# Attention and feed-forward block on Trainium2: the k sum read from its bank, the last exponential and the second m product moved up, output products by halves of the channels

## Chip, cores and metric

One Trainium2 chip, eight cores. Each core runs the same program on its own two sequences of the sixteen. The metric is the device time of the slowest core in microseconds (us), as a median of executions.

## What is computed

Linear attention with exponentials of q and k, a layer norm, then a feed-forward part with weights rounded to -1, 0 and 1, and another layer norm.

```python
q, k, v = proj(Wq, bq), proj(Wk, bk), proj(Wv, bv)   # 16 heads of 16
q_kern = exp(q - max(q, axis=-1)); k_kern = exp(k - max(k, axis=-1))
kv = einsum('bhsd,bhse->bhde', k_kern, v)
k_sum = sum(k_kern, axis=2)
denom = einsum('bhqd,bhd->bhq', q_kern, k_sum) + 1e-06
y = einsum('bhqd,bhde->bhqe', q_kern, kv) / denom[..., None]
x = layernorm(x + y @ Wo.T + bo)
Wq1, Wq2 = quantize(W1), quantize(W2)     # clip(round(W / (mean|W| + 1e-5)), -1, 1)
x = layernorm(x + relu(x @ Wq1.T + b1) @ Wq2.T + b2)
```

x is 16 x 512 x 256 in fp32; W1 and W2 are 1024 x 256 and 256 x 1024.

## The kernel before

Each core has two batches (sequences) b = 0, 1 of 512 tokens, in four tiles j of 128 tokens, and 256 channels in two halves c (or h) of 128. It is written in Bass: every engine has its own program in a fixed order, and semaphores tie them together. All values of the attention part lie in fp32. A matmul in fp32 shows in the trace as two passes.

The attention part of one batch goes as follows. TensorE projects q and k (first_part, second_part). VectorE adds the biases (qk_add, line 580) and takes the maximum of each head (qk_top, 585). POOL subtracts it (qk_less_top, 760), ScalarE takes the exponential (exp_tile, 462), POOL adds the four tiles of k (k_over_tiles, 770). TensorE sums that over tokens with a matrix of ones (k_total), into columns 0 to 255 of bank KV[b] of PSUM; for batch 1 the same product also totals the absolute weights of W1, so it waits for the first sums on ScalarE. It multiplies x by exp(k) (g_half), which ScalarE copies out (gt_out, 495), then Wv by that (kv_product), into columns 256 to 511 of the same bank KV[b].

The v bias enters as bv times the k sum, per channel. Before the change ScalarE copies the k sum out (k_sum_out, 491); VectorE multiplies the copy into exp(q) (q_by_k_sum, 593), reduces (denominators, 600), takes reciprocals (606, 608) and scales exp(q) (q_normalise, 614, four instructions). kv_finish (624, 627) adds bv times the k sum to the product and masks it to the heads. Then TensorE forms m = kv times Wo (m_product; ScalarE's m_out, 500), transposes q (q_transpose, 319; ScalarE's qt_out, 505), and multiplies the two (o_product(b, t), for tiles 2t and 2t+1).

VectorE adds x and the bias of the output (residual1, 647), takes statistics (654, 657), POOL takes the power -1/2 (788), VectorE normalises (669), TensorE transposes the result (x1_transpose, 348), and ffn1 begins. x + bo is made by a DMA that POOL issues (x_plus_bo, 778). Between these ScalarE rounds and clips the weights (sums 469, w_round 476, w_clip 484); weight_scale (638, 641) on VectorE gives it their scale. Line 255 is the helper of every matmul, so its rows are told apart by their tiles: k_tok is k_total, `qk_exp,xs` is g_half, `gt,wvo` is kv_product, `wvo,kv_t` is m_product, `m,q_t` is o_product.

TensorE's order from the second projection on: k_total(0), g_half(0,0), (0,1), (1,0), k_total(1), kv_product(0), g_half(1,1), second_weight_total, q_transpose(0), m_product(0), kv_product(1), o_product(0,0), (0,1), q_transpose(1), m_product(1), o_product(1,0), x1_transpose(0), o_product(1,1), ffn1.

Of the kernel before, what the change touches and what calls it, by code (L numbers as in the profile page):

```python
# [23 lines left out]
def attention_ffn_block(nc, x, lead_q, lead_k, lead_second, rest_second, x_second, w1_t, w2_t, wvo_t, consts, bo_b2, out):  # L24
# [10 lines left out]
    with ExitStack() as ctx:  # L35
# [3 lines left out]
        def per_batch(name, shape, dt=F32):  # L39
            return [sb(f"{name}{b}", shape, dt) for b in range(NB)]  # L40
# [42 lines left out]
        k_sum = per_batch("k_sum", [P, D])  # L83
# [67 lines left out]
        ksum_ready = sem("ksum_ready")  # L151
# [101 lines left out]
        def _(pe):  # L253
# [39 lines left out]
            def kv_product(b):  # L293

                pe.wait_ge(gt_ready, b + 1)
                pe.wait_ge(ksum_ready, b + 1)

                if b == 1:
                    pe.wait_ge(w_scaled, 1)
                pe.wait_ge(s_w["wvo"], 16)  # L300
                for h in range(ND):
                    for c in range(ND):
                        last = mm(ps[:, KV[b], D + h * P:D + (h + 1) * P], wvo[:, 0, c, h * P:(h + 1) * P],
                                  gt[b][:, c, h * P:(h + 1) * P], c == 0, c == ND - 1)
                last.then_inc(kv_done, 1)
# [17 lines left out]
            def o_product(b, t):  # L323

                for j in (2 * t, 2 * t + 1):
                    for c in range(ND):
                        pe.wait_ge(m_ready, ND * b + c + 1)
                        pe.wait_ge(qt_ready, ND * b + c + 1)
                        last = mm(ps[:, O[b][t], (j % 2) * D:(j % 2 + 1) * D],
                                  q_t[b][:, c, j * P:(j + 1) * P], m[b][:, c, :], c == 0, c == ND - 1)  # L330
                last.then_inc(o_done, 1)
# [103 lines left out]
            o_product(0, 0)  # L435
            o_product(0, 1)
            q_transpose(1)
            m_product(1)
# [19 lines left out]
        def _(act):  # L458
# [27 lines left out]
            def k_sum_out(b):  # L486
                act.wait_ge(ksum_done, b + 1)
                if b == 1:

                    act.wait_ge(w_scaled, 1)  # L490
                nc.scalar.copy(k_sum[b][:, :], ps[:, KV[b], 0:D]).then_inc(ksum_ready, 1)
# [48 lines left out]
            k_sum_out(0)  # L540
            exp_tile(1, 2)
            sums(0)
            exp_tile(1, 3)
            gt_out(0)
            sums(1)
            k_sum_out(1)
# [7 lines left out]
            w_round(1, 0)  # L554
            qt_out(1)
            m_out(1)
# [18 lines left out]
        def _(dve):  # L575
# [15 lines left out]
            def q_by_k_sum(b):  # L591
                dve.wait_ge(ksum_ready, b + 1)
                nc.vector.tensor_tensor(qk_sum[:, :, :], qk_exp[b][:, :, 0:D],  # L593
                                        k_sum[b][:, :].unsqueeze(1).to_broadcast([P, NJ, D]),
                                        ALU.mult).then_inc(q_times_ksum, 1)
# [21 lines left out]
            def kv_finish(b):  # L617

                dve.wait_ge(kv_done, b + 1)
                if b == 0:  # L620
                    dve.wait_ge(s_w["consts"], 16)
                for h in range(ND):
                    d = slice(h * P, (h + 1) * P)
                    nc.vector.scalar_tensor_tensor(kv_raw[b][:, d], k_sum[b][:, d], bv_col[:, h:h + 1],  # L624
                                                   ps[:, KV[b], D + h * P:D + (h + 1) * P], ALU.mult, ALU.add).then_inc(kv_biased, 1)
                dve.wait_ge(kv_biased, ND * b + ND)
# [94 lines left out]
            weight_scale(0)  # L721
            kv_finish(0)
            q_by_k_sum(1)
            denominators(1)
            den_reciprocals(1)
            weight_scale(1)
            q_normalise(1)
            kv_finish(1)
# [28 lines left out]
        def _(pool):  # L757
# [89 lines left out]
            k_over_tiles(0, 2)  # L847
            qk_less_top(1, 0)
            k_over_tiles(0, 3)
# [69 lines left out]
```

## Time and profile before

| | |
|---|---|
| median of 2 runs | 78.73 us (78.65 to 78.82) |
| the profiled execution | 79.12 us |
| its span, slowest core, first to last instruction | 77.3 us |
| spans of the eight cores | 76.2 to 77.3 us |
| busy share: TensorE, VectorE, ScalarE, POOL | 91%, 71%, 53%, 57% |

A row of a timeline gives the start, the duration, the engine, the line, the operation with output and inputs, and the count of instructions that it merges; brackets give the idle time of the engine before it and what ended that. The duration of a matmul reaches to the modelled end of its result, so neighbours overlap: the next pass starts earlier than the row's end. PEld is TensorE's load of weights, beside its products.

### The profile page before, as it was taken

What the parts mean: (1) busy time and instruction counts of PE and PEld (TensorE: products, weight loads), DVE (VectorE), ACT (ScalarE), POOL (GpSimd) and SP (SyncE); (2) the same over time, 40 slices, a digit from 0 to 9 for tenths busy, and PEclk for the clock granted to TensorE, in tenths of its full rate; (3) what the DMA queues carried; (4) which work ended last, traced back from release to release, by engine and by line L of the source; (5) the groups of instructions that cost most, each with busy time, mean ns of one, the idle gap of its engine ahead of it and who ended that gap; (6) DMA issues with size and microseconds to landing.
All of it is one profiled execution on the core that took longest, in us unless ns stands there. A gap on an engine that the chain in (4) does not pass through costs nothing.

```text
span 77.3 us, 1130 instructions; the slowest of 8 cores (76.2 to 77.3 us)
## 1 busy us (share of the span) xinstructions
PE 70.7 (91%) x382; PEld 59.1 (76%) x382; DVE 55.0 (71%) x115; ACT 40.9 (53%) x62; POOL 44.4 (57%) x64
## 2 busy tenths in 40 slices
PE   6999799999999699999999999999999999999600
PEld 6978436564788499989678888888889999999500
DVE  0000069999889989999899999999898007995640
ACT  6000003344499979997919499899771000366310
POOL 3000008899999915402574077859818999888420
PEclk9999999999999999999999999999999999999999
DMA  0998999999871059790000000000000999502821
GB/s 20 211 208 261 292 321 246 327 330 223 230 288 67 0 86 178 105 175 6 4 0 0 0 8 0 0 4 0 0 0 0 138 164 172 81 0 95 312 68 68
DMA packets 4854, 9.07 MB, mean 117 GB/s; under 512 B 368, under 2 KB 3056, under 8 KB 4848
## 3 DMA queue, kind: packets, MB, share of 16 engines
q1 hardware_dynamic: 2736, 6.90, 30.4%
q0 software_dynamic: 2112, 2.10, 18.9%
q8 instruction: 3, 0.05, 0.3%
q14 instruction: 3, 0.02, 0.1%
HBM read 5.85 MB, written 1.05 MB: 89 GB/s over the span
## 4 chain that ended last, share of the span: by engine, by line
PE 42%; DVE 21%; POOL 14%; DMA 10%; issue 6%; SPq 2%; POOLq 1%; DVEq 0%
PE ps L255 40%; DMA rest_sb<-rest_second 10%; POOL k_tok L770 7%; POOL qk_pre L760 5%; DVE qk_max L585 3%; DVE qk_pre L580 2%; DVE xs L669 2%; DVE stats L654 2%; DVE xs L647 2%; DVE qk_exp L614 2%; PE ps L348 2%; DVE den L600 2%; SPq L224 2%; DVE qk_sum L593 1%; DVE kv_raw L624 1%
## 5 line engine op out<-in xcount | busy, mean ns | idle before, releaser
L760 POOL TENSOR_TENSOR qk_pre<-qk_pre,qk_max 128x512 f32<-128x512 f32 x8 | 8.4, 1063 | 11.1 <-DVE qk_max L585 11.1
L255 PE MATMUL ps<-w2q,h_hi 128*128 128x256 f32 x64 | 14.6, 276 | 0.0
L255 PE MATMUL ps<-w2q,h_lo 128*128 128x256 f32 x64 | 14.6, 276 | 0.0
L462 ACT ACTIVATE qk_exp<-qk_pre 128x512 f32<-128x512 f32 x8 | 5.0, 629 | 15.5 <-POOL qk_pre L760 15.4
L580 DVE TENSOR_TENSOR qk_pre<-ps,rest_sb 128x512 f32<-128x512 f32 x8 | 5.5, 684 | 10.2 <-DMA rest_sb<-rest_second 10.2
L793 POOL TENSOR_TENSOR h_lo<-qk_pre,h_hi 128x512 fp32r<-128x512 f32 x8 | 11.2, 1808 | 1.7 <-ACT qk_pre L528 1.7
L255 PEld LDWEIGHTS ps<-w2q,h_hi 128*128 128x128 f32 x64 | 12.0, 188 | 0.0
L255 PEld LDWEIGHTS ps<-w2q,h_lo 128*128 128x128 f32 x64 | 12.0, 188 | 0.0
L533 ACT ACTIVATE xs<-xs,shift,rstd 128x256 f32<-128x256 f32 x7 | 4.2, 602 | 11.2 <-POOL shift L831 11.2
L255 PE MATMUL ps<-x_hi,w1q 128*128 128x512 f32 x32 | 9.9, 400 | 0.0
L255 PE MATMUL ps<-x_lo,w1q 128*128 128x512 f32 x32 | 9.6, 391 | 0.0
L788 POOL TENSOR_TENSOR rstd<-mv,minus_half 128x2 f32<-128x2 f32 x4 | 2.9, 722 | 8.8 <-DVE mv L657 8.8
L255 PE MATMUL ps<-m,q_t 128*128 128x256 f32 x32 | 7.6, 384 | 0.1
L699 DVE TENSOR_TENSOR xs<-ps,xs 128x256 f32<-128x256 f32 x8 | 3.3, 408 | 5.7 <-DMA xs<-bo_b_rows 4.3
L255 PE MATMUL ps<-qk_exp,xs 128*128 128x256 f32 x32 | 7.2, 379 | 0.0
L255 PE MATMUL ps<-lead_sb,xt_second 128*128 128x256 f32 (+1 forms) x24 | 7.0, 450 | 0.0
L255 PEld LDWEIGHTS ps<-x_lo,w1q 128*128 128x128 f32 x32 | 6.0, 188 | 1.3
L255 PE MATMUL ps<-lead_sb 128*128 128x256 f32 (+1 forms) x20 | 6.6, 487 | 0.4 <-DMA lead_sb<-lead_second 0.4
L255 PEld LDWEIGHTS ps<-m,q_t 128*128 128x128 f32 x32 | 5.8, 190 | 1.2 <-ACT m L500 0.5
L255 PEld LDWEIGHTS ps<-x_hi,w1q 128*128 128x128 f32 x32 | 5.9, 188 | 1.1
L525 ACT ACTIVATE h_hi<-ps,const_cols 128x512 fp32r<-128x512 f32 x8 | 5.5, 690 | 2.2 <-PE ps L255 2.1
L255 PEld LDWEIGHTS ps<-qk_exp,xs 128*128 128x128 f32 x32 | 6.0, 190 | 0.8
(82 smaller groups left out, 141.6 us busy)
## 6 DMA issues: line engine op xcount, KB each, us to landing
w<-w_t SPq DMA_DIRECT2D x4, 512.0 KB, 14.2
xs<-bo_b_rows POOLq DMA_DIRECT2D x4, 512.0 KB, 6.2
xs<-x SPq DMA_DIRECT2D x2, 512.0 KB, 13.8
xt_second<-x_second SPq DMA_DIRECT2D x1, 512.0 KB, 9.4
wvo<-wvo_t SPq DMA_DIRECT2D x1, 512.0 KB, 14.6
out<-xs SPq DMA_DIRECT2D x1, 512.0 KB, 2.8
out<-xs SPq DMA_DIRECT2D x4, 128.0 KB, 2.0
lead_sb<-lead_second SPq DMA_DIRECT2D x1, 384.0 KB, 7.2
```

The costliest lines, as they stand in the source:

```text
L224: sp.dma_start(dst, src).then_inc(signal, 16)
L255: return nc.tensor.matmul(dst, lhs, rhs, start=start, stop=stop)
L462: nc.scalar.activation(qk_exp[b][:, j, :], qk_pre[:, j, :], ACT.Exp).then_inc(exp_done, 1)
L525: nc.scalar.activation(h_hi[b][:, f, :], bank, ACT.Relu, bias=bias)
L533: nc.scalar.activation(xs[b][:, j, :], xs[b][:, j, :], ACT.Identity, scale=rstd2[b][:, j:j + 1], bias=shift2[b][:, j:j + 1]).then_inc(res_ ...
L580: nc.vector.tensor_tensor(qk_pre[:, j, :], ps[:, QK[b][j], :], bqk_rows, ALU.add).then_inc(qk_added, 1)
L585: nc.vector.tensor_reduce(qk_max[:, j, :], heads(qk_pre[:, j, :]), AX_X, ALU.max).then_inc(qk_maxed, 1)
L699: nc.vector.tensor_tensor(xs[b][:, j, :], ps[:, F2[j], 0:D], xs[b][:, j, :], ALU.add).then_inc(r2_done, 1)
L760: nc.gpsimd.tensor_tensor(heads(qk_pre[:, j, :]), heads(qk_pre[:, j, :]), qk_max[:, j, :].unsqueeze(2).to_broadcast([P, 2 * HEADS, HD]), A ...
L770: nc.gpsimd.tensor_tensor(k_tok[b][:, 0:D], before, qk_exp[b][:, j, D:2 * D], ALU.add).then_inc(k_tok_ready, 1)
L788: nc.gpsimd.tensor_tensor(rstd1[b][:, pair], mv1[b][:, pair, 1], minus_half[:, pair], ALU.pow).then_inc(rstd1_done, 1)
L793: nc.gpsimd.tensor_tensor(h_lo[b][:, f, :], h_full[:, i % NH, :], h_hi[b][:, f, :].bitcast(F32), ALU.subtract).then_inc(hlo_ready[0], 1)
```

## The change

1. k_sum_out and its tile are gone. q_by_k_sum reads the k sum from the bank. ScalarE makes bv times the k sum instead (bv_times_k_sum, two instructions of 128 columns, into bv_sum), and kv_finish adds that in one instruction of 256 columns where it had two.
2. One bank is read by two engines and written by a third, so new waits stand between them: bv_times_k_sum(b) waits for q_by_k_sum(b), and kv_product(b), which writes to the bank, waits for bv_times_k_sum(b).
3. VectorE's order: q_by_k_sum(1) ahead of kv_finish(0), and kv_finish(1) ahead of q_normalise(1).
4. ScalarE's order: the last exponential ahead of the first sums of weights, with bv_times_k_sum(0) before it; m_out(1) ahead of qt_out(1).
5. POOL's order: k_over_tiles(0,3) ahead of qk_less_top(1,0).
6. TensorE's order: m_product(1) ahead of o_product(0,1). o_product runs over the halves of the channels outside and the two tiles inside, and starts its accumulation once per bank.

```diff
@@ tensor
             def kv_product(b):
                 pe.wait_ge(gt_ready, b + 1)
-                pe.wait_ge(ksum_ready, b + 1)
+                pe.wait_ge(bv_k_sum, ND * b + ND)
             def o_product(b, t):
-                for j in (2 * t, 2 * t + 1):
-                    for c in range(ND):
-                        pe.wait_ge(m_ready, ND * b + c + 1)
-                        pe.wait_ge(qt_ready, ND * b + c + 1)
+                for c in range(ND):
+                    pe.wait_ge(m_ready, ND * b + c + 1)
+                    pe.wait_ge(qt_ready, ND * b + c + 1)
+                    for j in (2 * t, 2 * t + 1):
                         last = mm(ps[:, O[b][t], (j % 2) * D:(j % 2 + 1) * D],
-                                  q_t[b][:, c, j * P:(j + 1) * P], m[b][:, c, :], c == 0, c == ND - 1)
+                                  q_t[b][:, c, j * P:(j + 1) * P], m[b][:, c, :], c == 0 and j % 2 == 0, c == ND - 1 and j % 2 == 1)
             o_product(0, 0)
+            m_product(1)
             o_product(0, 1)
             q_transpose(1)
-            m_product(1)
             o_product(1, 0)
@@ scalar
-            def k_sum_out(b):
-                act.wait_ge(ksum_done, b + 1)
-                if b == 1:
-                    act.wait_ge(w_scaled, 1)
-                nc.scalar.copy(k_sum[b][:, :], ps[:, KV[b], 0:D]).then_inc(ksum_ready, 1)
+            def bv_times_k_sum(b):
+                act.wait_ge(s_w["consts"], 16)
+                act.wait_ge(q_times_ksum, b + 1)
+                for h in range(ND):
+                    d = slice(h * P, (h + 1) * P)
+                    nc.scalar.activation(bv_sum[b][:, d], ps[:, KV[b], d], ACT.Identity,
+                                         scale=bv_col[:, h:h + 1]).then_inc(bv_k_sum, 1)
             exp_tile(1, 1)
-            k_sum_out(0)
             exp_tile(1, 2)
+            bv_times_k_sum(0)
+            exp_tile(1, 3)
             sums(0)
-            exp_tile(1, 3)
             gt_out(0)
             sums(1)
-            k_sum_out(1)
+            bv_times_k_sum(1)
             w_round(0, 0)
...
             w_round(1, 0)
+            m_out(1)
             qt_out(1)
-            m_out(1)
@@ vector
             def q_by_k_sum(b):
-                dve.wait_ge(ksum_ready, b + 1)
+                dve.wait_ge(ksum_done, b + 1)
                 nc.vector.tensor_tensor(qk_sum[:, :, :], qk_exp[b][:, :, 0:D],
-                                        k_sum[b][:, :].unsqueeze(1).to_broadcast([P, NJ, D]),
+                                        ps[:, KV[b], 0:D].unsqueeze(1).to_broadcast([P, NJ, D]),
                                         ALU.mult).then_inc(q_times_ksum, 1)
             def kv_finish(b):
                 dve.wait_ge(kv_done, b + 1)
+                dve.wait_ge(bv_k_sum, ND * b + ND)
+                nc.vector.tensor_tensor(kv_raw[b][:, :], ps[:, KV[b], D:2 * D], bv_sum[b][:, :], ALU.add).then_inc(kv_biased, 1)
...
-                for h in range(ND):
-                    d = slice(h * P, (h + 1) * P)
-                    nc.vector.scalar_tensor_tensor(kv_raw[b][:, d], k_sum[b][:, d], bv_col[:, h:h + 1],
-                                                   ps[:, KV[b], D + h * P:D + (h + 1) * P], ALU.mult, ALU.add).then_inc(kv_biased, 1)
-                dve.wait_ge(kv_biased, ND * b + ND)
+                dve.wait_ge(kv_biased, b + 1)
             weight_scale(0)
+            q_by_k_sum(1)
             kv_finish(0)
-            q_by_k_sum(1)
             denominators(1)
             den_reciprocals(1)
             weight_scale(1)
+            kv_finish(1)
             q_normalise(1)
-            kv_finish(1)
@@ gpsimd
             k_over_tiles(0, 2)
+            k_over_tiles(0, 3)
             qk_less_top(1, 0)
-            k_over_tiles(0, 3)
```

## Rows read from the trace of the kernel before

**Rows 1.** The page: its head, and busy time by engine.

```profile
span 77.3 us, 1130 instructions; the slowest of 8 cores (76.2 to 77.3 us)
...
PE 70.7 (91%) x382; PEld 59.1 (76%) x382; DVE 55.0 (71%) x115; ACT 40.9 (53%) x62; POOL 44.4 (57%) x64
```

**Rows 2.** The waits view: engine and line that waited, releaser, us, times, longest.

```profile
PEld ps L255 <- ACT m L500: 0.5, 1, 0.5
...
PEld ps L348 <- DVE xs L669: 0.3, 1, 0.3
```

**Rows 3.** Table by stretches, 42 to 71 us: busy time (instructions), clock, DMA share, GB/s.

```profile
42.00:71.00 29.00, 29.00 (x191) 26.25 (x190) 22.65 (x47) 16.70 (x27) 22.21 (x28) 1.00 0.26 38
```

**Rows 4.** Timeline, TensorE's products: start us, us, tile, passes, idle before.

```profile
20.10 5.34 PE L255 MATMUL ps<-qk_exp,xs 128*128 128x256 f32 x24
26.05 0.70 PE L255 MATMUL ps<-k_tok,ones 128*128 128x257 f32 x2 [0.60 <-POOL k_tok L770]
...
30.25 1.03 PE L255 MATMUL ps<-wvo,kv_t 128*128 128x256 f32 x4
31.12 1.05 PE L255 MATMUL ps<-gt,wvo 128*128 128x128 f32 x8
32.01 3.67 PE L255 MATMUL ps<-m,q_t 128*128 128x256 f32 x16
...
39.39 1.31 PE L348 MATMUL ps<-const_cols,xs 128*128 128x128 f32 x8
```

**Rows 5.** Timeline, ScalarE.

```profile
21.58 0.63 ACT L462 ACTIVATE qk_exp<-qk_pre 128x512 f32<-128x512 f32 x1
...
27.44 0.37 ACT L491 COPY k_sum<-ps 128x256 f32<-128x256 f32 x1 [0.44 <-DVE w_scale L638]
27.71 1.24 ACT L476 ACTIVATE w<-w,rounder,w_inv 128x1024 f32<-128x1024 f32 x1
...
30.10 0.56 ACT L495 COPY gt<-ps 128x512 f32<-128x512 f32 x1
30.56 1.07 ACT L505 COPY q_t<-ps 128x512 f32<-128x512 f32 x2
31.52 0.67 ACT L500 COPY m<-ps 128x256 f32<-128x256 f32 x2
```

**Rows 6.** Timeline, VectorE.

```profile
21.48 2.16 DVE L593 TENSOR_TENSOR qk_sum<-qk_exp,k_sum 128x1024 f32<-128x1024 f32 x1 [0.52 <-ACT k_sum L491]
...
25.79 1.49 DVE L614 TENSOR_TENSOR qk_exp<-qk_exp,rden 128x256 f32<-128x256 f32 x4
...
27.38 0.16 DVE L641 RECIPROCAL w_inv<-w_scale 128x1 f32<-128x1 f32 x1
...
28.66 1.22 DVE L593 TENSOR_TENSOR qk_sum<-qk_exp,k_sum 128x1024 f32<-128x1024 f32 x1
...
36.08 0.66 DVE L647 TENSOR_TENSOR xs<-ps,xs 128x512 f32<-128x512 f32 x1
...
38.71 1.50 DVE L669 TENSOR_SCALAR xs<-xs,mv,rstd 128x256 f32<-128x256 f32 x2 [0.27 <-POOL rstd L788]
```

**Rows 7.** Timeline, POOL.

```profile
19.46 3.10 POOL L760 TENSOR_TENSOR qk_pre<-qk_pre,qk_max 128x512 f32<-128x512 f32 x3
22.51 1.73 POOL L770 TENSOR_TENSOR k_tok<-qk_exp 128x256 f32<-128x256 f32 x1
24.39 1.60 POOL L770 TENSOR_TENSOR k_tok<-k_tok,qk_exp 128x256 f32<-128x256 f32 x2
```

**Rows 8.** Groups by line over the whole span: busy us, mean ns, idle before.

```profile
L525 ACT ACTIVATE h_hi<-ps,const_cols 128x512 fp32r<-128x512 f32 x8 | 5.5, 690 | 2.2 <-PE ps L255 2.1
...
L580 DVE TENSOR_TENSOR qk_pre<-ps,rest_sb 128x512 f32<-128x512 f32 x8 | 5.5, 684 | 10.2 <-DMA rest_sb<-rest_second 10.2
...
L491 ACT COPY k_sum<-ps 128x256 f32<-128x256 f32 x2 | 0.7, 363 | 0.4 <-DVE w_scale L638 0.4
...
L693 DVE TENSOR_TENSOR bo_b_rows<-ps,bo_b_rows 128x256 f32<-128x256 f32 x1 | 0.4, 416 | 0.0
```

More of the change, by code:

```diff
@@ L82, in attention_ffn_block @@
         gt = per_batch("gt", [P, ND, D])
-        k_sum = per_batch("k_sum", [P, D])
+        bv_sum = per_batch("bv_sum", [P, D])
         kv_raw = per_batch("kv_raw", [P, D])
@@ L150, in attention_ffn_block @@
         ksum_done = sem("ksum_done")
-        ksum_ready = sem("ksum_ready")
+        bv_k_sum = sem("bv_k_sum")
         g_done = sem("g_done")
```

## The prediction

> **What bounds the kernel now.** I read the page first: the profiled core spans 77.3 us and TensorE is busy for 91% of it [rows 1]. Then the table by stretches: from 42 to 71 us TensorE works in all 29.00 us, at a granted clock of 1.00 [rows 3]. So the feed-forward part is a block of fixed length, and behind it only the last tile's tail is left. Anything this change can win or lose is the moment at which that block starts, 42.1 us. The question is therefore what releases the first ffn1 product, and for that I read each engine's timeline between 19 and 42 us.
>
> On TensorE [rows 4] there is one visible hole on the early side: g_half(1,0) ends at 20.10 + 5.34 = 25.44, and k_total(1) starts at 26.05, with 0.60 us put down to POOL's sum of k. On the late side the waits view has two short ones: 0.5 us for m_out(1) and 0.3 us ahead of x1_transpose(0) for L669 on VectorE [rows 2]. The second is the one that ends last. x1_transpose(0) waits for VectorE's second pair of normalise1(0), which starts at 38.71 and lasts 1.50 (to 40.21) [rows 6]; behind the transposes come only o_product(1,1) and ffn1. Going back on VectorE, that pair hangs on residual1(0,1), at 36.08 [rows 6], which needs o_product(0,1). The sixteen passes of o_product(0,0) and (0,1) run from 32.01 for 3.67 us, to 35.68 [rows 4], so this product was 0.40 us early; VectorE itself came late.
>
> The wait of 0.5 us for m_out(1) is the first trap: it lies before x1_transpose(0), which waits for VectorE anyway. Taking it away moves only o_product(1,0) ahead, and the transposes (at 39.39 [rows 4], their last two held up) then wait longer.
>
> ScalarE is the second engine to watch [rows 5]. From the k_sum copy at 27.44 it goes on without a hole through w_round, w_clip, gt_out(1) at 30.10, qt_out(0) at 30.56 and m_out(0) at 31.52. The first half of m is there at about 31.52 + 0.39 = 31.9, and o_product(0,0) starts at 32.01. gt_out(1) ends at 30.66, and kv_product(1) starts at 31.12. So ScalarE runs 0.1 us ahead of TensorE at m and 0.46 us ahead at gt. What makes it later by more than 0.1 us delays o_product(0,0).
>
> **The change, part by part.** I carry each engine forward in the program's new order, with durations from the rows.
>
> *POOL.* k_over_tiles(0,3) now goes ahead of qk_less_top(1,0). It must wait for k_over_tiles(0,2) before it; such a handover costs 0.15 us (the sum that starts at 22.51 ends at 24.24, the next starts at 24.39) [rows 7], where the old order had other work between. All of batch 1's subtractions are later by 0.15 to 0.2; I take 0.2. They ended at 22.56, so they end at 22.77. The sum of k for batch 0 comes 0.8 us sooner, but TensorE is still in its projections then, so at most 0.2 is won there, and g_half(1,0) ends at about 25.2.
>
> *q_by_k_sum(0).* It ran 2.16 us at 21.48 and its twin for batch 1 1.22 at 28.66 [rows 6]. The first lay beside POOL's subtraction (to 22.56), and POOL's sum beside it took 1.73 instead of 0.73 [rows 7]: the two engines took turns. The add of L580, which reads one operand from PSUM, kept 684 ns on average over eight, most beside POOL [rows 8]. The new form reads its total from PSUM. Bounds: 1.22 if it no longer meets POOL, 2.16 if it does. I take 1.24, next to the lower bound, since the PSUM row is the nearest. It also loses its wait of 0.52 for the copy. It then runs from about 20.93 to 22.18.
>
> What the trace says is what the Trainium skill says too (GPSIMD Engine Reference, Key points): POOL shares its SBUF interfaces with VectorE, and contention comes with VectorE instructions that have two SBUF inputs. By that rule alone this edit gives back 0.94 on VectorE and 1.0 on POOL, but it also points at q_normalise, which still has two SBUF inputs and now moves into POOL's sums.
>
> *That collision.* The reduction and the reciprocals between lasted 2.15 (23.64 to 25.79) [rows 6], so q_normalise(0) starts at 24.33. POOL, no longer held up, runs k_over_tiles(1,1) at 22.72, (1,2) at 23.60, (1,3) at 24.46. So the four instructions of q_normalise(0), 1.49 in all, and the last sum of k ask at the same time. Bounds: nothing, or each waits for all of the other (POOL 1.3, VectorE 0.73). I take turns as before: POOL done at about 25.45, q_normalise(0) at 26.4 instead of 25.74.
>
> *k_total(1)* needs POOL (25.45), TensorE (25.2) and the first weight sum. ScalarE's sums(0) now stands behind bv_times_k_sum(0) and the last exponential and ends at 25.34. So k_total(1) starts at 25.5: the hole of 0.60 is nearly gone, and this is all the gain there is on TensorE.
>
> *bv_times_k_sum.* No row shows a ScalarE operation of 128 PSUM columns with a scale from a pointer. From below: half of the copy's 363 ns [rows 8], 0.18 each. From above: L525, 512 PSUM columns with a pointer, 690 ns [rows 8]. m_out copies 256 columns in 0.39. I take 0.36 each with a step of 0.26 between starts, near the copy, because fewer columns save about what a pointer adds; 0.52 for the pair where the copy took 0.27 of ScalarE's time (27.44 to 27.71) [rows 5]. By the Trainium skill (ScalarE: Activation LUTs, What ACT_TABLE_LOAD costs), 186 ns + 0.833 ns per element and 93 ns for a pointer give 0.386 each, an estimate; with it the pair would cost about 0.03 more.
>
> *ScalarE's path to m.* The exponential of 21.58 starts 0.2 later (POOL). The pair for batch 0 adds 0.52; the copy it replaces stood before that exponential, in a hole. sums(0), exp(1,3), gt_out(0) and sums(1) only change places. The old wait of 0.44 ahead of k_sum_out(1) falls away. That leaves ScalarE free for bv_times_k_sum(1) at 27.61. But this now waits for q_by_k_sum(1), since the two engines read one bank: q_normalise(0) ends at 26.4, weight_scale(0) takes 0.2 more (the reciprocal alone 0.16 [rows 6]), q_by_k_sum(1) runs 26.58 to 27.82. So the pair starts at 27.87, and w_round(0,0) at 28.40 instead of 27.71: 0.69 later. Queued behind it are w_clip(0,0), gt_out(1), qt_out(0), m_out(0), all 0.69 later: gt_out(1) ends at 31.35, the first half of m at 32.6.
>
> *TensorE.* kv_product(1) starts at 31.40 and o_product(0,0) at 32.61 (before 32.01, +0.60). The output product by halves lets it start on the first half of m alone and adds no pass, since only the order of the eight matmuls differs; without it the start would be the same, because the second half came 0.33 behind. Then m_product(1), whose four passes hold TensorE for 0.87 (batch 0's start at 30.25, kv_product(1) follows at 31.12) [rows 4], stands ahead of o_product(0,1). Its operand is ready: kv_product(1) ends at 32.45 and kv_finish(1) needs 0.42 and 0.42 more (the PSUM + SBUF add L693 is 0.42 [rows 8]), 33.4, while TensorE comes there at 34.3. So o_product(0,1) ends at 32.61 + 3.67 + 0.87 = 37.15.
>
> *VectorE's end.* kv_finish(1) now precedes q_normalise(1), so VectorE is free of both at about 34.8. residual1(0,0) and its statistics take less than the 2.63 from 36.08 to 38.71 [rows 6], which also hold POOL's power; I take 1.7, so VectorE is at 36.5. residual1(0,1) starts at 37.20, for TensorE, instead of 36.08: +1.12. From there to the last row of the normalisation the chain is the same, and x1_transpose(0) and ffn1 come 1.12 later. VectorE saved some 2 us of its own work and spends it waiting.
>
> **Sum.** ScalarE: +0.20 (POOL's order) + 0.52 (pair 0) + 0.25 (pair 1 less the copy) − 0.54 (the old wait of 0.44 and the 0.10 by which neighbours overlap) + 0.26 (new wait) = 0.69. Less 0.09 of slack at m it is 0.60 on TensorE; + 0.87 (m_product(1)) − 0.35 (the residual's slack of 0.40, less 0.05 from TensorE's end to VectorE's start) = 1.12. I take 1.1. The profiled run took 79.12 with a span of 77.3, 0.39 above the median 78.73; the sum is a shift of its span, so it is added to the median: 78.73 + 1.1 = 79.8.
>
> **The rivals.**
>
> *POOL is starved* (slower). VectorE keeps the shared path through all of q_normalise(0), to 25.74, and the last sum of k ends at 26.45. k_total(1) starts at 26.5, weight_scale(0) at 27.2, q_by_k_sum(1) ends at 28.7 and ScalarE is 1.6 late instead of 0.69: 79.8 + 0.9 = 80.7. It decides from the point at which q_by_k_sum(1) ends after 28.3. For it: POOL's sum did wait a full 1.0 us once [rows 7]. Against: that was behind a single long instruction, and VectorE waited for POOL's just as long. Chance 0.17.
>
> *TensorE sets the pace* (not slower). The pairs cost 0.18 a piece, q_by_k_sum(1) is in time, and m comes as early as the closed hole allows, 0.6 to 0.8 sooner. Then o_product(0,1) ends at 35.68 + 0.87 − 0.7 = 35.85, VectorE starts its residual 0.2 sooner and the kernel takes 78.5. It decides from a first half of m before 31.4. Against: even with pairs at 0.18 ScalarE is hardly sooner than before. Chance 0.13.
>
> *ScalarE is late only by its own work.* No collision; the sum lacks the new wait and some of the pair: +0.5, 79.2. Chance 0.20.
>
> *Nothing moves:* m_product(1) fits in a slack that I don't see. 78.7, chance 0.08.
>
> **Numbers.** The forecast's own case, 79.5 to 80.3, has 0.42. The likeliest is 79.8. For 8 in 10 the range goes from 78.1 (all of the hole won and a little more) to 80.5. A measurement of this kernel can tell about 2% from no change, that is 77.2 and 80.3. Over 80.3 lie the starved case and a little of my own, 0.21; under 77.2 nearly nothing, since the holes of [rows 2, 4] sum to 1.4 and would all have to close, 0.02; between them 0.77.
>
> **What would show it.** Right: q_by_k_sum(0) near 1.24 us; POOL's first sum of batch 1 back at 0.73; k_total(1) near 25.5; ScalarE's gt_out(1) and m_out(0) 0.4 to 0.9 later; residual1(0,1) waiting for TensorE near 37.2; the block of ffn1 as long as before, only later. Wrong: o_product(0,0) at or before 32.0; residual1(0,1) at 36.1 or sooner; q_by_k_sum(0) still above 2 us.

## The result, and the profile after

The changed kernel is slower: ratio to the kernel before 1.0216, with a 95% interval of 1.0185 to 1.0248. The interval is clear of 1, but reaches to both sides of 2%. The ratio is taken over the executions in which no die ran slower than the other; over all of them the median is 80.91 us in 11 executions, beside 79.05 for the kernel before in 10. The forecast of 79.8 said slower by 1.4%; the measured time lies above the range, which ended at 80.5.

The page of the changed kernel shows core 3, which took 80.8 us in this execution while its neighbours took 78 to 79. It was late before the part that matters: its last maximum of batch 1 ends at 22.90, core 0's at 20.32. So all rows below are those of core 0:

```profile
core 0: 78.2 us, clock 0.996
...
core 3: 80.8 us, clock 0.986
```

The inputs landed at other times than in the run before, so times from the span's start don't compare. VectorE's last maximum of batch 1 ends at 20.96 in the kernel before and here at 19.63 + 0.69 = 20.32. Everything below is told as "+x" from that point. The stretch from there to the first ffn1 product is the number that matters: 42.08 − 20.96 = 21.12 before, 42.97 − 20.32 = 22.65 after, so +1.53. All eight cores of the two executions agree: 21.06 to 21.21 before, 22.65 to 22.70 after. Behind it nothing changed, as the table by stretches shows for 43 to 72 us (before: [rows 3]):

```profile
43.00:72.00 29.00, 29.00 (x191) 26.26 (x190) 22.60 (x48) 16.71 (x27) 22.13 (x29) 1.00 0.26 38
```

VectorE, timeline. Beside [rows 6]:

```profile
19.63 0.69 DVE L589 TENSOR_REDUCE qk_max<-qk_pre 128x32 f32<-128x512 f32 x1
20.23 1.21 DVE L597 TENSOR_TENSOR qk_sum<-qk_exp,ps 128x1024 f32<-128x1024 f32 x1
...
23.55 1.97 DVE L618 TENSOR_TENSOR qk_exp<-qk_exp,rden 128x256 f32<-128x256 f32 x4
...
25.72 1.20 DVE L597 TENSOR_TENSOR qk_sum<-qk_exp,ps 128x1024 f32<-128x1024 f32 x1
...
36.48 0.69 DVE L649 TENSOR_TENSOR xs<-ps,xs 128x512 f32<-128x512 f32 x1 [0.81 <-PE ps L255]
...
39.15 1.95 DVE L671 TENSOR_SCALAR xs<-xs,mv,rstd 128x256 f32<-128x256 f32 x2 [0.27 <-POOL rstd L790]
```

q_by_k_sum(0) fell from 2.16 to 1.21 us, and starts at once. q_normalise(0) rose from 1.49 to 1.97. residual1(0,1) waited 0.81 us for TensorE and came at +16.16 instead of +15.12. The last row is the surprise: the second pair of normalise1(0) took 1.95 instead of 1.50.

POOL, timeline, beside [rows 7]:

```profile
21.99 0.74 POOL L772 TENSOR_TENSOR k_tok<-qk_exp 128x256 f32<-128x256 f32 x1
22.87 1.69 POOL L772 TENSOR_TENSOR k_tok<-k_tok,qk_exp 128x256 f32<-128x256 f32 x2
...
38.35 0.77 POOL L790 TENSOR_TENSOR rstd<-mv,minus_half 128x2 f32<-128x2 f32 x1 [1.86 <-DVE mv L659]
39.11 1.04 POOL L811 TENSOR_TENSOR b1w_two<-w2q,const_cols 128x512 f32<-128x512 f32 x1
40.23 0.72 POOL L814 TENSOR_TENSOR b1w<-b1w_two 128x256 f32<-128x256 f32 x1
```

The first sum of batch 1 is back at 0.74. At the end, POOL goes straight from the power (L790) into b1_times_w2(0) (L811, L814), at 39.11: at that same moment VectorE's pair starts, released by the same L790. In the kernel before POOL's product came later than the pair, and the pair before it ran alone. Timelines of the kernel before, VectorE and POOL:

```profile
37.74 0.69 DVE L669 TENSOR_SCALAR xs<-xs,mv,rstd 128x256 f32<-128x256 f32 x2
```

```profile
39.02 1.04 POOL L809 TENSOR_TENSOR b1w_two<-w2q,const_cols 128x512 f32<-128x512 f32 x1 [0.35 <-ACT w2q L484]
```

Two such instructions undisturbed took 0.69 there (37.74), and the pair at 38.71 took 1.50 [rows 6].

ScalarE, timeline, beside [rows 5]:

```profile
27.02 0.62 ACT L494 ACTIVATE bv_sum<-ps,const_cols 128x128 f32<-128x128 f32 x2
27.54 1.24 ACT L478 ACTIVATE w<-w,rounder,w_inv 128x1024 f32<-128x1024 f32 x1
...
29.92 0.56 ACT L499 COPY gt<-ps 128x512 f32<-128x512 f32 x1
30.39 1.07 ACT L509 COPY q_t<-ps 128x512 f32<-128x512 f32 x2
31.34 0.67 ACT L504 COPY m<-ps 128x256 f32<-128x256 f32 x2
```

The pair bv_times_k_sum(1) takes 0.52 from start to start of the next. w_round(0,0) starts at +7.22 (before +6.75), 0.47 later.

TensorE, timeline, beside [rows 4]:

```profile
24.74 0.67 PE L255 MATMUL ps<-k_tok,ones 128*128 128x257 f32 x2 [0.26 <-ACT w1q L471]
...
30.54 1.16 PE L255 MATMUL ps<-gt,wvo 128*128 128x128 f32 x8 [0.59 <-ACT gt L499]
31.79 1.99 PE L255 MATMUL ps<-m,q_t 128*128 128x256 f32 x8
33.62 1.03 PE L255 MATMUL ps<-wvo,kv_t 128*128 128x256 f32 x4
34.48 1.89 PE L255 MATMUL ps<-m,q_t 128*128 128x256 f32 x8
...
40.35 0.44 PE L350 MATMUL ps<-const_cols,xs 128*128 128x128 f32 x2 [0.38 <-DVE xs L671]
41.15 0.44 PE L350 MATMUL ps<-const_cols,xs 128*128 128x128 f32 x2 [0.36 <-DVE xs L671]
...
42.97 1.28 PE L255 MATMUL ps<-x_hi,w1q 128*128 128x512 f32 x4
```

k_total(1) came at +4.42 instead of +5.09, held by ScalarE's first weight sum for 0.26. Then kv_product(1) waited 0.59 for gt_out(1), and o_product(0,0) started at +11.47 instead of +11.05. At x1_transpose(0) TensorE waited twice for L671, where before it waited once, for 0.3 [rows 2].

So the loss of 1.53 has two parts: 0.42 up to o_product(0,0), and 1.11 between o_product(0,0) and ffn1, which took 10.07 us before and 11.18 after (10.07 to 10.10 and 11.18 to 11.20 over the eight cores).

### The profile page after: what moved, and what is told of

Same layout as the page of the kernel before. It is cut to its first block, busy times and chain, and to the rows that moved or that the text cites. A ratio compares the mean times of both kernels' runs of the same rounds, so it can differ in the third digit from the quotient of the medians.

```text
span 80.8 us, 1125 instructions; the slowest of 8 cores (78.0 to 80.8 us)
## 1 busy us (share of the span) xinstructions
PE 72.8 (90%) x382; PEld 60.6 (75%) x382; DVE 54.8 (68%) x113; ACT 41.4 (51%) x64; POOL 43.6 (54%) x64
## 4 chain that ended last, share of the span: by engine, by line
PE 53%; DVE 11%; ACT 10%; POOL 10%; issue 7%; DMA 5%; POOLq 1%; DVEq 0%; ACTq 0%
PE ps L255 51%; POOL qk_pre L762 5%; DMA lead_sb<-lead_q 5%; POOL k_tok L772 3%; DVE qk_max L589 3%; DVE qk_pre L584 2%; ACT w2q L471 2%; DVE xs L671 2%; PE ps L350 2%; ACT w1q L486 1%; ACT w L478 1%; ACT q_t L509 1%; ACT qk_exp L464 1%; ACT bv_sum L494 1%; POOL rstd L790 1%
## 5 line engine op out<-in xcount | busy, mean ns | idle before, releaser
L790 POOL TENSOR_TENSOR rstd<-mv,minus_half 128x2 f32<-128x2 f32 x4 | 2.9, 721 | 11.3 <-DVE mv L659 11.3
L255 PE MATMUL ps<-lead_sb 128*128 128x256 f32 (+1 forms) x20 | 8.1, 589 | 0.6 <-DMA lead_sb<-lead_q 0.6
L255 PEld LDWEIGHTS ps<-lead_sb 128*128 128x128 f32 x20 | 5.7, 291 | 2.5 <-issue 1.4
```

The source lines that it names most:

```text
L255: return nc.tensor.matmul(dst, lhs, rhs, start=start, stop=stop)
L790: nc.gpsimd.tensor_tensor(rstd1[b][:, pair], mv1[b][:, pair, 1], minus_half[:, pair], ALU.pow).then_inc(rstd1_done, 1)
```

## The experiments

In all of them the stretch is taken on core 0 unless the text says otherwise, and the ratio is to the kernel before, measured beside it.

**E1: the m product back in its place.**

```diff
             o_product(0, 0)
-            m_product(1)
             o_product(0, 1)
             q_transpose(1)
+            m_product(1)
             o_product(1, 0)
@@ scalar
-            m_out(1)
             qt_out(1)
+            m_out(1)
```

> The changed kernel with m_product(1) back behind q_transpose(1) on TensorE and m_out(1) back behind qt_out(1) on ScalarE; nothing else. Theory (the m product stands on the path to residual1(0,1)): o_product(0,1) and residual1(0,1) come 0.8 to 0.9 us sooner than in the changed kernel; POOL's product of b1 then no longer meets normalise1(0,1), which gives up to 0.45 more; o_product(1,0) waits for m_out(1) again and takes some back. From the last maximum of batch 1 to the first ffn1 product: 21.4 to 21.6 us (before 21.12, changed 22.65), time about 79.4. Rival (the m product is hidden, ScalarE's lateness makes it all): as the changed kernel, 80.7, 22.6 us.

Measured: ratio 0.998 (0.993 to 1.003), stretch 21.33, just under the theory's 21.4 to 21.6. residual1(0,1) at +15.31, 0.85 sooner than in the changed kernel. The pair of normalise1(0,1) took 0.73, as it does undisturbed (E5 to E7):

```profile
38.56 0.73 DVE L671 TENSOR_SCALAR xs<-xs,mv,rstd 128x256 f32<-128x256 f32 x2 [0.27 <-POOL rstd L790]
```

Undoing this one part gives back 1.32 of 1.53. But it does two things at once: it moves the residual by 0.85, and it moves the pair away from POOL's product, which starts only at 39.12 here, when the pair has 0.17 us to go.

**E2: POOL's product moved behind rstd_1(1,0).**

```diff
-            b1_times_w2(0)
             rstd_1(1, 0)
+            b1_times_w2(0)
             rstd_1(1, 1)
```

> The changed kernel with POOL's b1_times_w2(0) behind rstd_1(1,0); nothing else. Theory (POOL's two-input products hold up VectorE's second pair of normalise1(0)): that pair falls from 1.95 to 1.50 us, the stretch from the last maximum to ffn1 from 22.65 to 22.2, time 80.25. Rival (the pair is longer for a reason of its own, or TensorE would wait anyway): pair 1.95, or stretch 22.65, time 80.7.

Measured: ratio 1.020 (1.012 to 1.027). The stretch fell to 21.46, more than the theory's 22.2, and the time didn't fall at all. Timeline of VectorE, then of POOL:

```profile
39.76 0.73 DVE L671 TENSOR_SCALAR xs<-xs,mv,rstd 128x256 f32<-128x256 f32 x2 [0.27 <-POOL rstd L790]
...
43.26 0.72 DVE L664 SCALAR_TENSOR_TENSOR shift<-mv,rstd 128x2 f32<-128x2 f32 x1
...
47.01 2.14 DVE L671 TENSOR_SCALAR xs<-xs,mv,rstd 128x256 f32<-128x256 f32 x2
```

```profile
42.91 1.05 POOL L811 TENSOR_TENSOR b1w_two<-w2q,const_cols 128x512 f32<-128x512 f32 x1
44.03 0.74 POOL L814 TENSOR_TENSOR b1w<-b1w_two 128x256 f32<-128x256 f32 x1
...
46.41 3.88 POOL L795 TENSOR_TENSOR h_lo<-qk_pre,h_hi 128x512 fp32r<-128x512 f32 x3
```

The first pair is at 0.73. The product at 42.91 and 44.03 now holds up VectorE's small mean_shift1 (the row of 0.72 us; 0.15 in the changed kernel), and normalise1(1,1) at 47.01 meets three h_low of POOL and takes 2.14 instead of 1.17. VectorE, late from there on, holds up TensorE at several places of ffn1, as the waits view shows for its h parts and x1_low, and from ffn1 to ffn2 it takes 17.44 us instead of 15.98:

```profile
PEld ps L255 <- DVE h_lo L689: 0.9, 3, 0.5
...
PEld ps L255 <- DVE x_lo L677: 0.7, 2, 0.4
```

The same collision, one stage further on. Half of the theory held, and its price was too low: taking the collision away from the first place gives 1.19 us of the stretch, and the second place takes 1.46 behind it.

**E3: the m product up, in the kernel before.** The orders of m_out(1) and kv_finish(1) that go with it are changed too; o_product stays as it was.

```diff
             o_product(0, 0)
+            m_product(1)
             o_product(0, 1)
             q_transpose(1)
-            m_product(1)
@@ scalar
+            m_out(1)
             qt_out(1)
-            m_out(1)
@@ vector
+            kv_finish(1)
             q_normalise(1)
-            kv_finish(1)
```

> The kernel before with part 6 alone: m_product(1) ahead of o_product(0,1), m_out(1) ahead of qt_out(1), kv_finish(1) ahead of q_normalise(1). Theory: residual1(0,1) starts 0.5 us later than before (0.87 of the product less the slack of 0.35), and the pair of normalise1(0) meets POOL's product of b1 (+0.45 if so): stretch 21.6 to 22.1, time 79.5 to 80.0. Rival (the wait for m_out(1) that it removes was worth its 0.5): stretch 20.6 to 20.8, time 78.6.

Measured: ratio 1.023 (1.007 to 1.038), stretch 22.19, just over the theory's 22.1. o_product(0,0) stands where it was (+11.05), residual1(0,1) 0.57 later, and the pair meets the product:

```profile
37.82 1.96 DVE L669 TENSOR_SCALAR xs<-xs,mv,rstd 128x256 f32<-128x256 f32 x2 [0.27 <-POOL rstd L788]
```

```profile
37.79 1.04 POOL L809 TENSOR_TENSOR b1w_two<-w2q,const_cols 128x512 f32<-128x512 f32 x1
38.91 0.72 POOL L812 TENSOR_TENSOR b1w<-b1w_two 128x256 f32<-128x256 f32 x1
```

From o_product(0,0) to ffn1 it takes 11.14 us, as in the changed kernel (11.18). So this order by itself makes the whole second loss, and the rival, that the removed wait for m_out(1) was worth its 0.5, is out.

**E4: the bank reading alone.** The changed kernel with all orders of the kernel before, except q_by_k_sum(1) ahead of kv_finish(0), and with the old o_product:

```diff
@@ tensor (against the changed kernel)
-            m_product(1)
             o_product(0, 1)
             q_transpose(1)
+            m_product(1)
@@ scalar
             bv_times_k_sum(0)
-            exp_tile(1, 3)
             sums(0)
+            exp_tile(1, 3)
...
-            m_out(1)
             qt_out(1)
+            m_out(1)
@@ vector
-            kv_finish(1)
             q_normalise(1)
+            kv_finish(1)
@@ gpsimd
-            k_over_tiles(0, 3)
             qk_less_top(1, 0)
+            k_over_tiles(0, 3)
```

> The k sum read from the bank and bv times it on ScalarE, with their waits and q_by_k_sum(1) ahead of kv_finish(0), all other orders as before. Theory (ScalarE becomes late at gt_out(1) and m_out(0) because its pair waits for VectorE): w_round(0,0) starts about 1.0 us later than before, counted from the last maximum, o_product(0,0) 0.9 to 1.0 later, residual1(0,1) 0.6 later; stretch 21.7, time 79.65. Rival (VectorE's saved 1.0 us and the shorter collision carry through): stretch 20.6 or less, time 78.5.

Measured: stretch 22.09, ratio 1.010 (0.998 to 1.022), so the time itself doesn't tell it from 1. w_round(0,0) at +8.00 (1.25 later than before), o_product(0,0) at +12.25 (1.20 later); from there to ffn1 9.84. The theory held for the mechanism, but both delays were larger than the 1.0 it gave them, and the stretch 0.4 longer than its 21.7. With the last exponential behind the weight sum, VectorE's saved microsecond is spent waiting, and ScalarE is later still.

**E5 and E6: POOL's product where POOL had nothing to do,** in the kernel before and in the changed kernel:

```diff
-            b1_times_w2(0)
             rstd_1(1, 0)
             rstd_1(1, 1)
             for f in range(0, NF, 2):
                 h_low(0, f)
+                if f == 4:
+                    b1_times_w2(0)
```

> The kernel before with POOL's b1_times_w2(0) moved behind the third h_low of batch 0, where POOL stood idle for 1.25 us; nothing else. Theory (VectorE's normalise1(0,1) and POOL's two-input products take turns, in the kernel before too): the pair of normalise1(0,1) falls from 1.50 to 0.73 us, the stretch from the last maximum to ffn1 from 21.12 to about 20.4, time 0.7 below before. Rival (1.50 is simply what two such instructions take from a cold start, the collision in the changed kernel is only the 0.45 above it): pair 1.50, stretch 21.1, time as before.

> The changed kernel with the same move of b1_times_w2(0). Theory (the collision costs the changed kernel 1.2 us, and moving the product behind rstd_1(1,0) only carried it to normalise1(1,1)): stretch 21.45 instead of 22.65, normalise1(1,1) at 1.17, from ffn1 to ffn2 16.0 us and not 17.4, time 1.2 below the changed kernel, 0.4 above before. Rival (the product has to run somewhere on POOL and delays the feed-forward part by as much): from ffn1 to ffn2 17.0 or more, time as the changed kernel.

The pair of normalise1(0,1) in E5 and in E6, VectorE's timeline:

```profile
38.44 0.73 DVE L669 TENSOR_SCALAR xs<-xs,mv,rstd 128x256 f32<-128x256 f32 x2 [0.27 <-POOL rstd L788]
```

```profile
39.15 0.73 DVE L671 TENSOR_SCALAR xs<-xs,mv,rstd 128x256 f32<-128x256 f32 x2 [0.27 <-POOL rstd L790]
```

E5: the pair fell from 1.50 to 0.73, so the kernel before had the collision too. But the stretch fell only from 21.12 to 20.93. Counted from o_product(0,0) it fell from 10.07 to 9.80. So the collision cost 0.27 there, not 0.7: o_product(1,0) kept TensorE busy until the transposes in both, and only their last ones had waited for VectorE. (No ratio came out of E5.)

E6, TensorE:

```profile
31.80 1.99 PE L255 MATMUL ps<-m,q_t 128*128 128x256 f32 x8
...
41.80 1.28 PE L255 MATMUL ps<-x_hi,w1q 128*128 128x512 f32 x4
```

Ratio 1.007 (1.003 to 1.011), stretch 21.61, so 1.04 of the 1.53 is gone. On this core w_round(0,0) and o_product(0,0) came 0.14 later than in the changed kernel (+7.36, +11.61); on core 2, where w_round(0,0) came at +7.22 as there, the stretch was 21.47, and 1.18 is gone. normalise1(1,1) took 1.16; from ffn1 to ffn2 it took 16.01. The product costs nothing behind the third h_low. The rival is out.

**E8: gt_out(1) sooner.**

```diff
             w_round(0, 0)
+            gt_out(1)
             w_clip(0, 0)
-            gt_out(1)
             qt_out(0)
```

> The changed kernel with gt_out(1) ahead of w_clip(0,0) on ScalarE; nothing else. Theory (ScalarE's lateness at gt_out(1) delays kv_product(1), o_product(0,0) and so residual1(0,1)): gt_out(1) starts 1.15 us sooner, kv_product(1) goes on without its wait of 0.59, o_product(0,0) comes 0.4 to 1.0 sooner, the pair of normalise1(0,1) no longer meets b1's product: stretch 20.6 to 21.5. Rival (m_out(0) alone holds o_product(0,0), and it still stands behind w_clip(0,0) in no case sooner): o_product(0,0) as in the changed kernel, stretch 22.65.

The rival held in the main. kv_product(1) goes on without its wait, and TensorE then stands in front of o_product(0,0):

```profile
31.90 2.00 PE L255 MATMUL ps<-m,q_t 128*128 128x256 f32 x8 [0.75 <-ACT m L504]
```

o_product(0,0) at +11.43 (changed kernel +11.47), stretch 22.61, ratio 1.018 (1.014 to 1.022). On this core w_round(0,0) was 0.16 late (+7.38); counted from it, o_product(0,0) came after 4.05 us instead of 4.25. So 0.20 was won, not the theory's 0.4 to 1.0, and from o_product(0,0) to ffn1 it still took 11.18. The wait of 0.59 in the changed kernel's profile was for the most part no loss of its own: take it away and 0.75 stands one product later. What holds that product is m_out(0).

**E7: a rearranged version.** Five orders differ from the changed kernel: m_product(1) between o_product(0,1) and q_transpose(1); the copies gt_out(1), qt_out(0) and m_out(0) ahead of w_clip(0,0); m_out(1) and qt_out(1) ahead of w_round(1,0); q_normalise(1) ahead of kv_finish(1); and E6's move.

```diff
             o_product(0, 0)
-            m_product(1)
             o_product(0, 1)
+            m_product(1)
             q_transpose(1)
@@ scalar
             w_round(0, 0)
-            w_clip(0, 0)
             gt_out(1)
             qt_out(0)
             m_out(0)
+            w_clip(0, 0)
             w_round(0, 1)
             w_clip(0, 1)
-            w_round(1, 0)
             m_out(1)
             qt_out(1)
+            w_round(1, 0)
@@ vector
-            kv_finish(1)
             q_normalise(1)
+            kv_finish(1)
@@ gpsimd: b1_times_w2(0) as in E6
```

> A version meant to beat both. The changed kernel with: m_product(1) behind o_product(0,1) but ahead of q_transpose(1); on ScalarE gt_out(1), qt_out(0) and m_out(0) ahead of w_clip(0,0), and m_out(1), qt_out(1) ahead of w_round(1,0); q_normalise(1) ahead of kv_finish(1); b1_times_w2(0) behind the third h_low. Theory (the three faults of the change are ScalarE late, m_product(1) on the path, POOL's collision; with them gone the closed hole and the bank reading pay): residual1(0,1) 1.0 us sooner than before from the last maximum (14.1), stretch 19.7 to 20.0, time 1.1 to 1.4 below before. Rival (the path moves to the DMA of x + bo or to ScalarE): residual1(0,1) not before 15.1, stretch 21, time as before.

Measured: ratio 0.991 (0.988 to 0.995). It beats both, the kernel before by 0.9%, or 0.7 us, where the theory said 1.1 to 1.4. Stretch 20.27, a little over the theory's 20.0; residual1(0,1) at +14.09. ScalarE's and TensorE's timelines:

```profile
28.07 1.24 ACT L478 ACTIVATE w<-w,rounder,w_inv 128x1024 f32<-128x1024 f32 x1
29.21 0.58 ACT L499 COPY gt<-ps 128x512 f32<-128x512 f32 x1
29.67 1.09 ACT L509 COPY q_t<-ps 128x512 f32<-128x512 f32 x2
30.63 0.68 ACT L504 COPY m<-ps 128x256 f32<-128x256 f32 x2
```

```profile
31.21 3.62 PE L255 MATMUL ps<-m,q_t 128*128 128x256 f32 x16
...
36.90 1.97 PE L255 MATMUL ps<-m,q_t 128*128 128x256 f32 x8 [0.33 <-ACT q_t L509]
38.70 1.04 PE L350 MATMUL ps<-const_cols,xs 128*128 128x128 f32 x8
39.57 1.89 PE L255 MATMUL ps<-m,q_t 128*128 128x256 f32 x8
41.12 1.28 PE L255 MATMUL ps<-x_hi,w1q 128*128 128x512 f32 x4
```

w_round(0,0) is at +7.22, as in the changed kernel. With w_clip behind, o_product(0,0) starts at +10.36, 1.11 sooner than there; the four other orders come later in their engines' programs and can't have moved it. From o_product(0,0) to ffn1 it takes 9.91.

**E9 to E12.** These four ran where TensorE had its clock lowered through the stretch in question: 0.81 granted, where the other profiles show 1.00. As a mean over the stretch that lies between the levels of 1.2 and 2.4 GHz; TensorE was busy in all of it, 5.00 of 5.00 us in the row below (table by stretches, E12). On the cores used below it was back at 1.00 from 28 to 30 us on. The four stretches don't compare with those above; only intervals that begin once the clock is back do. Of the four, only E9 and E12 gave a ratio.

```profile
23.00:28.00 5.00, 5.00 (x21) 4.24 (x20) 4.37 (x8) 4.14 (x7) 4.39 (x5) 0.81 0.03 13
```

E9 is the changed kernel with all three copies ahead of w_clip(0,0):

```diff
             w_round(0, 0)
-            w_clip(0, 0)
             gt_out(1)
             qt_out(0)
             m_out(0)
+            w_clip(0, 0)
```

> The changed kernel with gt_out(1), qt_out(0) and m_out(0) all ahead of w_clip(0,0) on ScalarE; nothing else. It prices ScalarE's lateness. Theory (m_out(0) is what held o_product(0,0), as the run with gt_out(1) alone showed): o_product(0,0) at 10.4 us from the last maximum instead of 11.45, residual1(0,1) at 15.0 instead of 16.15, the pair of normalise1(0,1) still meets b1's product at 1.95; stretch 21.5, time 1.1 below the changed kernel. Rival (m_product(1) or VectorE's wait for kv_done holds residual1(0,1) in place): o_product(0,0) sooner but residual1(0,1) at 15.8 or later, stretch 22.3.

On core 4, where the clock was back by 28 us, o_product(0,0) to ffn1 took 22.37 − 11.21 = 11.16, as in the changed kernel (11.18). So what ScalarE gives or takes in front of o_product(0,0) reaches the end undiminished. residual1(0,1) at +15.80 and the stretch of 22.37 are the rival's numbers, but not for its reason: w_round(0,0) itself came at +8.03, 0.81 later than in the changed kernel. Counted from there (30.09, with the clock back), o_product(0,0) comes after 3.18 us instead of 4.25 and residual1(0,1) after 7.77 instead of 8.94, as the theory has it. The ratio, 1.014 (1.002 to 1.025), belongs to another clock.

E10 is E7 with the m product up again; E12 is the same kernel once more.

```diff
             o_product(0, 0)
+            m_product(1)
             o_product(0, 1)
-            m_product(1)
             q_transpose(1)
@@ vector
+            kv_finish(1)
             q_normalise(1)
-            kv_finish(1)
```

> The rearranged version with m_product(1) ahead of o_product(0,1) and kv_finish(1) ahead of q_normalise(1), as the change has them. It prices the m product where nothing else is late. Theory: residual1(0,1) 0.85 us later than in the rearranged version (14.95 instead of 14.09), stretch 21.1 instead of 20.27, time 0.8 above it. Rival (VectorE is late for its own reasons and the product is free): 14.1, stretch 20.3.

> The rearranged version with m_product(1) up, once more, because its first run had TensorE at a granted clock of 0.81 over the stretch in question. In that run the time from o_product(0,0) to ffn1 was 9.90 us against 9.91 in the rearranged version without it, though residual1(0,1) came 0.86 later. New theory (the m product costs the end nothing where o_product(1,0), not VectorE, is the last to arrive at x1_transpose(0)): at full clock o_product(0,0) at 10.4, residual1(0,1) at 15.0, stretch 20.3, against 20.27 of the rearranged version and 21.61 of the changed kernel without the collision; the difference to the latter, 1.3, is the price of ScalarE's order. Old theory (the m product stands on the path wherever it is put ahead of o_product(0,1)): stretch 21.1.

residual1(0,1) came 4.59 us behind o_product(0,0) (E7: 3.73), the expected 0.86 more. Yet from o_product(0,0) to ffn1 it took 21.27 − 11.37 = 9.90 on core 4 of E10 and 21.19 − 11.29 = 9.90 on core 0 of E12, against 9.91 in E7. E12, TensorE on core 0:

```profile
33.92 1.89 PE L255 MATMUL ps<-m,q_t 128*128 128x256 f32 x8
...
43.82 1.28 PE L255 MATMUL ps<-x_hi,w1q 128*128 128x512 f32 x4
```

The old theory of the m product falls: where nothing meets, it is free here. E12's ratio is 0.994 (0.988 to 1.000), which can't be told from 1. Its expected stretch of 20.3 at full clock wasn't seen, since the lowered clock came again, and E10's time gives no verdict.

E11 is the kernel before, with its copy, and E7's orders:

```diff
@@ against the kernel before
             o_product(0, 1)
+            m_product(1)
             q_transpose(1)
-            m_product(1)
@@ scalar
             w_round(0, 0)
-            w_clip(0, 0)
             gt_out(1)
             qt_out(0)
             m_out(0)
+            w_clip(0, 0)
...
-            w_round(1, 0)
-            qt_out(1)
             m_out(1)
+            qt_out(1)
+            w_round(1, 0)
@@ gpsimd: b1_times_w2(0) as in E5
```

> The kernel before, with its copy of the k sum, and the orders of the rearranged version for ScalarE, for m_product(1) and for b1_times_w2(0). It tells what reading the bank is worth. Theory (the closed hole ahead of k_total(1) is worth 0.5 to 0.7 once ScalarE lets TensorE use it): k_total(1) at 5.1 and o_product(0,0) at 11.0 as before, stretch 20.7 to 20.9, against 20.27 with the bank; time 0.3 below before. Rival (the orders alone bring all of the rearranged version's gain): stretch 20.3.

Its stretch on core 4 was 21.28, E10's 21.27. At this clock TensorE itself paces g_half (24 passes in 6.48 us, 5.34 in the changed kernel), so k_total(1) came at +5.20 in both, without a wait, and the bank reading had no hole to close. What the bank reading is worth at full clock stays open.

## Why the prediction missed

Time from o_product(0,0) to ffn1 puts it in one view:

| | normalise1(0,1) meets POOL's product | it doesn't |
|---|---|---|
| m_product(1) behind o_product(0,1) | 10.07 (before) | 9.80 (E5), 9.84 (E4), 9.85 (E1), 9.91 (E7), 9.96 (E11) |
| m_product(1) ahead of it | 11.18 (changed, E8), 11.14 (E3), 11.16 (E9) | 10.00 (E6, E2), 9.90 (E10, E12) |

"Meets" stands for a pair that takes longer than 0.73 for it; in E1 and E4 POOL's product starts in the pair's last 0.2 us and doesn't lengthen it.

The m product alone costs nothing to 0.2 us, the meeting alone 0.27 (before against E5); together they cost 1.3 (11.18 against E1's 9.85). The stretch from o_product(0,0) on is TensorE's own work of about 9.8, and VectorE's chain runs beside it with little slack. The m product delays that chain by 0.85 at next to no cost of its own, since TensorE has to do it anyway. The collision lengthens it: by 0.77 in the kernel before, where only one instruction of the pair is held up, and by 1.22 in the changed kernel, where both are. The first overruns the slack by 0.27; the second, on top of the m product, shows almost whole (11.18 against E6's 10.00). A full meeting with the m product behind was not run. With the slack of 0.5 that the kernel before had (0.77 less 0.27) it would cost some 0.7, an estimate.

Point by point:

- **What bounds the kernel.** Right: the ffn block kept its 29.00 of 29 us, and the change's cost is the shift of its start.
- **POOL and q_by_k_sum(0).** Right: 1.24 forecast, 1.21 measured; POOL's sum at 0.74.
- **The collision at q_normalise(0).** Right in kind, and VectorE paid for it: 1.97 for 1.49. POOL's two sums took 1.69, with 1.60 before [rows 7]. The case "POOL is starved" didn't happen. Its 80.7 lies nearest to the measured 80.91, but that is chance: it wanted q_by_k_sum(1) to end after 28.3 (+7.34), and it ended at 26.92 (+6.60).
- **k_total(1).** Forecast +4.54 (25.5), measured +4.42. What came last was ScalarE's weight sum.
- **ScalarE's lateness.** Forecast 0.69 at w_round(0,0) and 0.60 at o_product(0,0); measured 0.47 and 0.42. The pair cost its 0.52; the new wait of 0.26 for q_by_k_sum(1) didn't come at all. That product started at +5.40 and not +5.62 and ended at 26.92, and ScalarE's pair at 27.02 shows no idle time before it.
- **m_product(1).** Forecast residual1(0,1) 1.12 later, measured 1.04. That step of the sum, +0.87 − 0.35, was the right arithmetic for VectorE's chain. As a price for the end it was wrong: by E6, E10 and E12 the m product costs nothing to 0.2 by itself.
- **The step that failed:** "From there to the last row of the normalisation the chain is the same". It wasn't. In the kernel before, POOL's product started 0.31 us after the pair's first instruction, at 39.02 against 38.71, and met only the second one: by themselves the two took 0.41 and 1.17 us. In the changed kernel residual1(0,1) is late, so the weights are ready first, and POOL's product and VectorE's pair are released by the same instruction, L790. Both instructions of the pair are held up: 1.15 and 0.88. The sum lacks this term, and a bound for it lay in the trace before: the pair at 1.50, beside its neighbour at 0.69.

The sum put together anew: 0.42 + 1.11 = 1.53. In E6, with the meeting gone and all else as changed, the second part is 10.00, which is 1.18 less and even 0.07 under the kernel before. So the second part is the meeting, once the m product is ahead; E1 shows that taking the m product back removes it as well. The first part is ScalarE: E8 shows TensorE waiting 0.75 for m_out(0), and in E7, with the copies ahead of w_clip, o_product(0,0) starts at +10.36. The forecast's 1.12 was made of 0.60 for ScalarE, half too much, and 0.52 for the m product, where the meeting's 1.11 stood.

The rest of the miss lies outside this sum. The forecast was added to 78.73, and the kernel before has since shown 79.05, which is 0.3 of the 1.1 us between 79.8 and 80.91; the stretch is 0.4. By the ratio the change cost 1.7 us, of which core 0's stretch shows 1.53; no run explains the last 0.2.

I had used the rule on SBUF interfaces (the Trainium skill, GPSIMD Engine Reference, Key points) for VectorE's instructions with two SBUF inputs only. Its sentence names two kinds, those "in a 2-port perf mode or with two SBUF inputs". normalise1 is a tensor_scalar with one SBUF tensor as input (its mean and its power are scalars per partition). The rows show that it contends, 0.73 undisturbed and 1.95 beside POOL's product. That it does so as one of the first kind is not shown: its undisturbed 0.41 us is no shorter than the 0.42 of the two-input product of kv_finish (L629, 256 columns). Read whole, the rule would at least have put the question to L669.

E8 shows another thing that a view of waits hides: the 0.59 for gt_out(1) and the wait that E8 laid open ahead of m had one cause, ScalarE's place in its queue, and taking away the first alone gave 0.20.

## What to carry to other kernels

Where two engines hold each other up, ask not only whether an edit makes or removes a meeting, but at what moment each side is released: a chain that comes 1 us later can run into work that it used to pass. Before moving work ahead on an engine that is the bound, price the chain beside it: the product itself cost nothing to 0.2 us, and the slack that it used up was what had hidden the collision. And in a fixed order on the engine that copies results out, put the copies that feed the bound engine ahead of preparation for a later stage; in E7 that brought o_product(0,0) 1.11 us sooner.

## What the runs showed of the hardware that I had not expected

A VectorE tensor_scalar with a single SBUF input (128 x 256, fp32) is held up by POOL's two-input products as a two-input instruction is: two of them took 0.73 us alone, 1.50 where one was held up, 1.95 where both were, and in ffn1 1.17 beside one h_low and 2.14 beside three. POOL was undisturbed in this (L811 took 1.04 us beside the pair, and 1.04 to 1.07 moved away from it in E5 and E6); VectorE waited. And a two-input instruction no longer met POOL once one of its inputs came from a bank of PSUM: q_by_k_sum(0) took 1.21 us while POOL's subtractions ran (to 22.03), where it had taken 2.16 with both in SBUF.
